# An expert network on Trainium2: from every expert for every token to tiles of tokens sorted by expert

## The chip, the cores and the metric

One core of one Trainium2 chip runs the whole kernel. The metric is the device time of one launch, in microseconds (us). TensorE multiplies matrices, VectorE and ScalarE work element by element, GpSimd (POOL in the profile) does elementwise work and issues indirect transfers, and SyncE (SP) issues the other transfers between DRAM and the on-chip memory.

## The reference

64 sequences of 81 tokens (49 image patches and 32 text tokens) of width 256 pass an embedding, causal attention with 16 heads, a mixture of attention heads (8 query experts, 2 per token) and a mixture of feed-forward experts. The last part is what the change touches:

```python
def _topk_gates(logits, k):
    top_vals, top_idx = jax.lax.top_k(logits, k)
    g = jax.nn.softmax(top_vals, axis=-1)
    onehot = jax.nn.one_hot(top_idx, logits.shape[-1], dtype=logits.dtype)
    return jnp.einsum('...k,...ke->...e', g, onehot)

def _moe_ffn(x, gate_w, w1, b1, w2, b2):
    gates = _topk_gates(x @ gate_w, KF)                                 # 16 experts, KF = 2
    h = jax.nn.relu(jnp.einsum('bsd,edh->bseh', x, w1) + b1)            # 256 to 128
    out = jnp.einsum('bseh,ehd,bse->bsd', h, w2, gates)                 # 128 to 256
    return out + jnp.einsum('bse,ed->bsd', gates, b2)
```

Everything is float32.

## The kernel before

The tokens go through in 16 groups (G) of four sequences, 324 tokens (GT), seen as three tiles (NT) of 108 (TT) where tokens lie on partitions. `loop` runs a body for g = 0, then a hardware loop for g = 1 to 14, then a body for g = 15. Each engine has its own program with the same stages: attention scores (`s1_scores`) with softmax and product over four sequences, output projection, two layer norms, the second attention with relative scores that go to DRAM and come back skewed (`rel_scratch`), its output, then the last norm and the expert logits. The front of group g + 1 (patches, embedding, first norm, queries, keys, values) is done within the body of group g.

The experts of group g run one iteration later, inside the body of group g + 1. They are cut into 32 units (UNITS): "up" e and "down" e for each of the 16 experts. `fill(n)` puts the next n units at places written out by hand in each engine's program. Every expert is computed for all 324 tokens, and the gates, zero for 14 of 16 experts, are multiplied into the hidden values. A unit has six float32r matmuls of 324 columns, because each operand is split into a high and a low part (w1_hi, w1_lo, xn2_hi, xn2_lo and so on); up has a seventh, bfloat16, that spreads one expert's gates over the partitions. VectorE splits w1 once, in group 0 (16 chunks that SyncE loads one by one), b2 once, the tokens and hidden values each time; ScalarE and POOL split w2 each time. Group 0 has no experts to fill with (`do_b` is false); those of group 15 come after its body. ScalarE stores each group's output.

On VectorE a chain of dependent steps is ordered by `step`, which lets an instruction signal and waits for it. On POOL the first work of a group's attention is `s1_less_max`, which subtracts the row maximum from the scores. The order of everything is the order in which it is written.

## Time and profile before

| | us |
|---|---|
| two timed runs | 2255.11 and 2297.96, median 2276.53 |
| the profiled execution, span from first to last instruction | 2275.1 |
| TensorE busy | 2136.5 |
| VectorE busy | 1187.6 |
| ScalarE busy | 944.9 |
| GpSimd busy | 592.6 |

The busy times are of the profiled execution, whose own time the page gives as its span; it lies 1.4 us under the median of the two runs. They overlap one another, and a matmul counts as busy until its modelled end, though the next has started by then.

### The profile page before, as it was taken

The page shows a single profiled execution, that of the slowest core. Times are in us where ns is not written, and L with a number is a line of the kernel's source. Part 1 is how long each engine was busy: PE and PEld are TensorE (multiplying, and loading weights), DVE is VectorE, ACT ScalarE, POOL GpSimd, SP SyncE. Part 2 cuts the span into 40 slices and gives each one's busy share as a digit, 9 for nine tenths or more (in the row PEclk, how much of TensorE's full clock was granted, in tenths as well). Part 3 has the DMA queues.
Part 4 walks back from the last instruction along what each step waited for, and adds up shares of the span by engine and source line. Part 5 has one row for each costly group of instructions (what it writes and reads, how often), then busy time and mean ns, then how long its engine had stood idle before and what let it go on. Part 6 is the DMA issues. An engine that isn't in the chain of part 4 may idle for free.

```text
span 2275.1 us, 38156 instructions
## 1 busy us (share of the span) xinstructions
PE 2136.5 (94%) x13376; PEld 1789.2 (79%) x13376; DVE 1187.6 (52%) x3105; ACT 944.9 (42%) x2225; POOL 592.6 (26%) x614
## 2 busy tenths in 40 slices
PE   6789999999999999999999999999999999999988
PEld 6668787787877878788787887878788787887866
DVE  3346553654546445553555546555554654546453
ACT  2234534444434344443445344444443444344333
POOL 2013221331313223231322313223231322313222
PEclk8679989999999899998989999998999989999998
DMA  3220200102010020200202011020200202010010
GB/s 123 68 58 2 56 10 18 48 1 57 8 43 22 1 58 7 56 10 1 64 1 56 10 36 30 1 58 7 56 10 9 56 1 56 10 40 12 1 45 12
DMA packets 115368, 69.24 MB, mean 30 GB/s; under 512 B 66269, under 2 KB 110438, under 8 KB 114834
## 3 DMA queue, kind: packets, MB, share of 16 engines
q1 hardware_dynamic: 113298, 61.58, 10.4%
q10 hardware_dynamic: 1920, 5.31, 0.7%
q8 instruction: 137, 2.24, 0.4%
q14 instruction: 13, 0.11, 0.0%
HBM read 34.69 MB, written 32.18 MB: 29 GB/s over the span
## 4 chain that ended last, share of the span: by engine, by line
issue 48%; PE 31%; POOL 13%; DVE 5%; DMA 1%; ACT 1%; SPq 1%; POOLq 0%; DVEq 0%; ACTq 0%
POOL w_lo L1032 5%; PE pa L718 3%; PE pa L551 3%; PE pa L574 2%; POOL scores_room L1046 2%; PE pa L643 2%; POOL sr L1069 2%; POOL sr L1021 2%; PE pa L659 2%; PE p_up L494 1%; PE pa L457 1%; PE pa L563 1%; PE pa L679 1%; PE p_acc L505 1%; POOL rstd L1015 1%
## 5 line engine op out<-in xcount | busy, mean ns | idle before, releaser
L830 ACT ACTIVATE hid_hi<-gated 128x324 fp32r<-128x324 f32 x256 | 121.0, 473 | 439.4 <-PE p_acc L508 362.7
L1032 POOL TENSOR_TENSOR w_lo<-ff_w,w_hi 128x256 fp32r<-128x256 f32 x256 | 199.0, 780 | 347.8 <-ACT w_hi L835 347.3
L1193 DVE SCALAR_TENSOR_TENSOR gated<-p_up,ff_b,gate 128x324 f32<-128x324 f32 x256 | 141.3, 552 | 199.5 <-PE p_up L496 194.3
L1046 POOL TENSOR_TENSOR scores_room<-scores_room,s2max 108x486 f32<-108x486 f32 x128 | 127.9, 999 | 318.1 <-DVE s2max L1250 318.1
L494 PE MATMUL p_up<-xn_hi,w_hi 128*128 128x324 f32 x512 | 193.4, 378 | 12.6 <-DVE gated L1193 12.6
L551 PE MATMUL pa<-qeT,sr 128*108 128x81 f32 x1536 | 184.7, 282 | 17.8 <-issue 14.6
L551 PEld LDWEIGHTS pa<-qeT,sr 128*108 128x108 f32 x1536 | 175.1, 195 | 26.6 <-issue 22.7
L505 PE MATMUL p_acc<-hid_hi,w_hi 128*128 128x324 f32 x512 | 194.1, 379 | 0.7 <-POOL w_lo L1032 0.5
L1069 POOL TENSOR_TENSOR sr<-sr,scores_room 108x486 f32<-108x486 f32 x48 | 65.3, 1361 | 455.7 <-DMA scores_room<-rel_scratch 455.7
L1015 POOL TENSOR_TENSOR rstd<-vareps,neg_half 108x3 f32<-108x3 f32 x64 | 54.5, 852 | 480.1 <-DVE vareps L1137 480.1
L718 PE MATMUL pa<-moa_ow,ctxT 128*108 128x256 f32 x768 | 175.2, 381 | 0.5 <-ACT ctxT L936 0.5
L507 PE MATMUL p_acc<-hid_hi,w_lo 128*128 128x324 f32 x512 | 168.0, 328 | 0.0
L1169 DVE SCALAR_TENSOR_TENSOR hid_lo<-gated,hid_hi 128x324 fp32r<-128x324 f32 x256 | 158.4, 619 | 17.9 <-ACT hid_hi L830 17.9
L508 PE MATMUL p_acc<-hid_lo,w_hi 128*128 128x324 f32 x512 | 167.5, 327 | 0.0
L496 PE MATMUL p_up<-xn_lo,w_hi 128*128 128x324 f32 x512 | 165.6, 323 | 0.0
L495 PE MATMUL p_up<-xn_hi,w_lo 128*128 128x324 f32 x512 | 165.0, 322 | 0.0
L659 PE MATMUL pa<-krel,qeT 128*108 128x242 f32 x768 | 163.5, 369 | 0.0
L574 PE MATMUL pa<-ctxT,p1T 81*81 81x17 f32 x2048 | 160.9, 226 | 0.5 <-ACT p1T L872 0.5
L574 PEld LDWEIGHTS pa<-ctxT,p1T 81*81 81x81 f32 x2048 | 160.0, 157 | 1.0 <-ACT p1T L872 0.8
L718 PEld LDWEIGHTS pa<-moa_ow,ctxT 128*108 128x108 f32 x768 | 130.3, 173 | 35.7 <-issue 5.9
L659 PEld LDWEIGHTS pa<-krel,qeT 128*108 128x108 f32 x768 | 131.5, 173 | 27.2
L1303 DVE COPY sr<-pa 108x484 f32<-108x484 f32 x64 | 42.4, 662 | 206.5 <-PE pa L659 206.5
(168 smaller groups left out, 4375.2 us busy)
## 6 DMA issues: line engine op xcount, KB each, us to landing
rel_scratch<-sr SPq DMA_DIRECT2D x64, 407.5 KB
xT<-x_in SPq DMA_DIRECT2D x16, 588.0 KB, 3.7
scores_room<-rel_scratch SPq DMA_DIRECT2D x128, 51.3 KB
out<-src ACTq DMA_DIRECT2D x16, 324.0 KB
scores_room<-rel_scratch SPq DMA_DIRECT2D x128, 34.2 KB
scores_room<-rel_scratch SPq DMA_DIRECT2D x128, 17.1 KB
hT<-txt_in SPq DMA_DIRECT2D x32, 64.0 KB, 2.0
gated<-ff_w_in SPq DMA_DIRECT2D x16, 128.0 KB, 2.2
```

What stands on the lines that cost most here:

```text
L494: mm(p_up[:, 0:GT], w1_hi[:, e, c, :], xn2_hi[:, c, :], start=(c == 0), stop=False)
L495: mm(p_up[:, 0:GT], w1_lo[:, e, c, :], xn2_hi[:, c, :], start=False, stop=False)
L496: last = mm(p_up[:, 0:GT], w1_hi[:, e, c, :], xn2_lo[:, c, :], start=False, stop=(c == DC - 1))
L505: mm(p_acc[m][:, 0:GT], w2_hi[:, e % 2, cols], hid_hi[:, e % 2, :], start=(e == 0), stop=False)
L507: mm(p_acc[m][:, 0:GT], w2_lo[:, e % 2, cols], hid_hi[:, e % 2, :], start=False, stop=False)
L508: last = mm(p_acc[m][:, 0:GT], w2_hi[:, e % 2, cols], hid_lo[:, e % 2, :], start=False, stop=False)
L551: last = mm(pa[2 * (b % 2) + c][0:PT, i * T:(i + 1) * T], q8[:, c, b, i * PT:(i + 1) * PT], kT[:, c, b * T:(b + 1) * T], start=True, stop= ...
L574: last = mm(pa[2 * (b % 2) + 1][0:T, h * (HD1 + 1):(h + 1) * (HD1 + 1)], p1T[:, h * T:(h + 1) * T], v_aug[:, b, h, :], start=True, stop=True)
L659: last = mm(pa[n % 4][0:PT, i * KW:(i + 1) * KW], qeT[:, b, (2 * j + i) * PT:(2 * j + i + 1) * PT], krel[:, b, :], start=True, stop=True)
L718: mm(dst, ctxT[:, e, t * TT:(t + 1) * TT], moa_ow[:, e, :], start=(e == 0), stop=False)
L1032: nc.gpsimd.tensor_tensor(w2_lo[:, e % 2, :], ff_w2[:, e, :], w2_hi[:, e % 2, :].bitcast(F32), ALU.subtract).then_inc(w2lo_pool.sem, 1)
L1046: nc.gpsimd.tensor_tensor(s1[:, b % 2, c], s1[:, b % 2, c], s1max[:, b % 2, c].unsqueeze(2).broadcast_to((PT, NP, T)), ALU.subtract).then_ ...
```

## The change

The experts leave the loop. In each group VectorE now finds the two best experts of each token and their gates, and marks them in `chosen2`. TensorE counts, with a triangular matrix (`before`) and one of ones (`every`), how many earlier tokens of the group chose each expert; with the running counts in `taken` this gives each choice a row (`slot`) in a DRAM buffer with a region of 8192 rows for each expert. POOL scatters the normalised tokens (`x2n`) to these rows by six indirect DMAs of 108 rows of 1 KB. The residual, gates, experts and slots of all groups stay on the chip (`base`, `all_gates`, `all_experts`, `all_slots`).

After the loop POOL writes 128 zero rows behind each region's last row (17 indirect DMAs), and VectorE works out which rows 96 tiles of 128 rows begin at. For each tile SyncE loads 128 tokens (128 KB) and the weights of its expert (128 rows of 769 numbers, 394 KB: w1, w2, b2 and b1 side by side), TensorE transposes and multiplies in plain float32, ScalarE applies the norm's scale and bias and the ReLU, VectorE adds b2, and SyncE stores the tile to a second DRAM buffer. Three tiles (DEPTH) are in hand at a time. Last, POOL gathers the two expert rows of each token by 96 indirect DMAs of 108 rows, VectorE weighs them and adds the residual, and SyncE stores the output, 48 pieces.

```diff
             loop(sp, body)
-            sp.wait_ge(out_free.sem, 16 * (G + 1))
             for b in range(NB):
                 sp.wait_ge(rel_out[b].sem, 16 * G)
             sp.wait_ge(gates_out.sem, 16 * G)
...
+            sp.wait_ge(plan_dve.sem, 1)
+            sp.wait_ge(scattered.sem, scattered.at(G, 0))
+            sp.wait_ge(padded.sem, padded.at(1, 0))
+            rows = []
+            for i in range(TILES + 2):
+                if i < TILES:
+                    s = i % DEPTH
+                    if i % 4 == 0:
+                        _, rows = nc.values_load_multi_w_load_instructions(
+                            tile_row_i[0:1, i:i + 4], engines=[mybir.EngineType.SP], min_val=0, max_val=EF * REGION)
+                    row = rows[i % 4]
+                    if i >= DEPTH:
+                        sp.wait_ge(xT_tile_ps.sem, i - DEPTH + 1)
+                    sp.dma_start(x_tile[:, s, :], x2_dram.ap()[bass.ds(row, TILE), :]).then_inc(x_tile_in[s].sem, 16)
+                    if i >= DEPTH:
+                        sp.wait_ge(y_tile_dve.sem, i - DEPTH + 1)
+                    sp.dma_start(w_tile[:, s, :], A["ff_w"][bass.ds((row >> 13) * 128, 128), :]).then_inc(w_tile_in[s].sem, 16)
+                if i >= 2:
+                    sp.wait_ge(y_tile_dve.sem, i - 1)
+                    sp.dma_start(y_dram.ap()[(i - 2) * TILE:(i - 1) * TILE, :],
+                                 y_tile[:, (i - 2) % DEPTH, :]).then_inc(y_tile_out[(i - 2) % DEPTH].sem, 16)
+            for t in range(G * NT):
+                sp.wait_ge(done_dve.sem, t + 1)
+                sp.dma_start(out[t // NT, :, t % NT, :], done[:, t % DEPTH, :]).then_inc(out_done[t % DEPTH].sem, 16)
+            for i in range(DEPTH):
+                sp.wait_ge(out_done[i].sem, 16 * len(range(i, G * NT, DEPTH)))
...
                 s1_scores(0, (0, 1))
-                if do_b:
-                    gates_transposed(gb)
-                s1_scores(1, (0,))
-                fill(1)
-                s1_scores(1, (1,))
-                fill(1)
+                s1_scores(1, (0, 1))
...
-                    fill(1)
...
-                fill(FILL_LN)
...
-                else:
-
-                    gb = g
-                    left = iter(UNITS)
-                    gates_transposed(gb)
-                    fill(2 * EF)
-                    b_end()
+
+
+                pe.wait_ge(chosen2_dve.sem, chosen2_dve.at(g, 1))
+                mm(p_acc[1][:, 0:(NT + 1) * EF], before[:, :], chosen2[:, :, :].rearrange("p n e -> p (n e)"),
+                   start=True, stop=False)
+                for t in range(NT):
+                    last = mm(p_acc[1][:, (t + 1) * EF:(NT + 1) * EF].rearrange("p (n e) -> p n e", e=EF), every[:, :],
+                              chosen2[:, t:t + 1, :].broadcast_to((TT, NT - t, EF)), start=False, stop=(t == NT - 1))
+                last.then_inc(rank_ps.sem, 1)
...
+            def turn(i):
+
+                pe.wait_ge(x_tile_in[i % DEPTH].sem, x_tile_in[i % DEPTH].at(i // DEPTH, 16))
+                if i >= 2:
+                    pe.wait_ge(xT_tile_act.sem, i - 1)
+                for c in range(DC):
+                    last = nc.tensor.transpose(pa[i % 2][:, c * TILE:(c + 1) * TILE],
+                                               x_tile[:, i % DEPTH, c * 128:(c + 1) * 128], ident[:, :])
+                last.then_inc(xT_tile_ps.sem, 1)
+
+            def up(i):
+
+                pe.wait_ge(w_tile_in[i % DEPTH].sem, w_tile_in[i % DEPTH].at(i // DEPTH, 16))
+                pe.wait_ge(xT_tile_act.sem, i + 1)
+                if i >= 2:
+                    pe.wait_ge(hid_act.sem, i - 1)
+                for c in range(DC):
+                    last = mm(pa[2 + i % 2][:, 0:TILE], w_tile[:, i % DEPTH, c * FH:(c + 1) * FH], xT_tile[:, i % 2, c, :],
+                              start=(c == 0), stop=(c == DC - 1))
+                last.then_inc(up_ps.sem, 1)
+
+            def down(i):
+
+                pe.wait_ge(hid_act.sem, i + 1)
+                if i >= 2:
+                    pe.wait_ge(y_tile_dve.sem, i - 1)
+                mm((p_up, p_gate)[i % 2][0:TILE, 0:D], hid[:, i % 2, :], w_tile[:, i % DEPTH, DC * FH:DC * FH + D],
+                   start=True, stop=True).then_inc(y_tile_ps.sem, 1)
+
+            for i in range(TILES + 2):
+                if i < TILES:
+                    turn(i)
+                if 1 <= i <= TILES:
+                    up(i - 1)
+                if i >= 2:
+                    down(i - 2)
...
+            for i in range(TILES + 1):
+                if i < TILES:
+
+                    act.wait_ge(xT_tile_ps.sem, i + 1)
+                    if i >= 2:
+                        act.wait_ge(up_ps.sem, i - 1)
+                    for c in range(DC):
+                        last = A_(xT_tile[:, i % 2, c, :], pa[i % 2][:, c * TILE:(c + 1) * TILE], ACT.Identity,
+                                  scale=ln2[:, 0, c:c + 1], bias=ln2[:, 1, c:c + 1])
+                    last.then_inc(xT_tile_act.sem, 1)
+                if i >= 1:
+
+                    act.wait_ge(up_ps.sem, i)
+                    if i >= 3:
+                        act.wait_ge(y_tile_ps.sem, i - 2)
+                    A_(hid[:, (i - 1) % 2, :], pa[2 + (i - 1) % 2][:, 0:TILE], ACT.Relu,
+                       bias=w_tile[:, (i - 1) % DEPTH, WROW - 1:WROW]).then_inc(hid_act.sem, 1)
...
                     queries1(g + 1)
-                else:
-                    gb = g
-                    left = iter(UNITS)
-                    fill(2 * EF)
+
+                pool.wait_ge(slot_dve.sem, slot_dve.at(g, 1))
+                nc.gpsimd.tensor_tensor(pool_pad[:, :], neg_half[:, 0:1], neg_half[:, 0:1], ALU.mult)
+                for t in range(NT):
+                    for k in range(2):
+                        nc.gpsimd.indirect_dma_start(
+                            out=x2_dram.ap(), out_offset=bass.IndirectOffsetOnAxis(ap=slot_i[:, 2 * t + k:2 * t + k + 1], axis=0),
+                            in_=x2n[:, t, :], in_offset=None).then_inc(scattered.sem, 16)
...
+            pool.wait_ge(pad_dve.sem, 1)
+            for e in range(EF + 1):
+                nc.gpsimd.indirect_dma_start(
+                    out=x2_dram.ap(), out_offset=bass.IndirectOffsetOnAxis(ap=pad_rows[:, e:e + 1], axis=0),
+                    in_=done_room[:, 0, :], in_offset=None).then_inc(padded.sem, 16)
+
+            pool.wait_ge(rows_dve.sem, 1)
+            pool.wait_ge(padded.sem, padded.at(1, 0))
+            for i in range(DEPTH):
+                pool.wait_ge(y_tile_out[i].sem, 16 * len(range(i, TILES, DEPTH)))
+            for t in range(G * NT):
+                if t >= DEPTH:
+                    pool.wait_ge(done_dve.sem, t - DEPTH + 1)
+                for k in range(2):
+                    nc.gpsimd.indirect_dma_start(
+                        out=y_got[:, t % DEPTH, k, :], out_offset=None, in_=y_dram.ap(),
+                        in_offset=bass.IndirectOffsetOnAxis(ap=y_rows[:, 2 * t + k:2 * t + k + 1], axis=0)
+                    ).then_inc(y_got_in[t % DEPTH].sem, 16)
...
+                dve.wait_ge(scattered.sem, scattered.at(g, 0))
+                normalise(g, moa_x, x2n, 5 if do_next else 4, norm_dve)
+                step(g, V.tensor_tensor(base[:, bass.ds(g * NT, NT), :], h_res[:, :, :], moa_x[:, :, :], ALU.add))
...
+                V.tensor_tensor(apart[:, :], top2[:, :, 1], top2[:, :, 0], ALU.subtract).then_inc(apart_dve.sem, 1)
+                for n in range(NT):
+                    last = V.max_index(index8[:, n, :], top2[:, n, :], lg[:, n * EF:(n + 1) * EF])
+                step(g, last)
+                step(g, V.tensor_copy(expert[:, :].rearrange("p (n k) -> p n k", k=2), index8[:, :, 0:2]))
+                step(g, V.tensor_tensor(pick[:, :, :], count[0:TT, :].unsqueeze(1).broadcast_to((TT, NT * 2, EF)),
+                                        expert[:, :].unsqueeze(2).broadcast_to((TT, NT * 2, EF)), ALU.is_equal))
...
+                V.tensor_tensor(chosen2[:, 0:NT, :], pair[:, :, 0, :], pair[:, :, 1, :], ALU.add).then_inc(chosen2_dve.sem, 1)
...
+                dve.wait_ge(rank_ps.sem, rank_ps.at(g, 1))
+                step(g, V.tensor_tensor(rank[:, :, :], p_acc[1][0:TT, 0:NT * EF].rearrange("p (n e) -> p n e", e=EF),
+                                        taken[0:TT, 0:EF].unsqueeze(1).broadcast_to((TT, NT, EF)), ALU.add))
+                V.tensor_tensor(taken[:, 0:EF], taken[:, 0:EF], p_acc[1][:, NT * EF:(NT + 1) * EF], ALU.add)
+                step(g, V.tensor_tensor(pair, pair, rank[:, :, :].unsqueeze(2).broadcast_to((TT, NT, 2, EF)), ALU.mult))
+                step(g, V.tensor_reduce(slot[:, :], pick[:, :, :], AX.X, ALU.add))
+                V.tensor_copy(all_slots[:, bass.ds(g * NT * 2, NT * 2)], slot[:, :])
+                V.tensor_copy(slot_i[:, :], slot[:, :]).then_inc(slot_dve.sem, 1)
...
+            V.tensor_tensor(pad_rows[:, :], taken[:, :], row_no[:, :].broadcast_to((128, EF + 1)), ALU.add)
+            V.memset(done_room[:, 0, :], 0.0).then_inc(pad_dve.sem, 1)
...
+            V.tensor_scalar(tile_row_i[:, :], tile_row[:, :], float(EF * REGION), None, ALU.min).then_inc(plan_dve.sem, 1)
...
+            for i in range(TILES):
+
+                dve.wait_ge(y_tile_ps.sem, i + 1)
+                if i >= DEPTH:
+                    dve.wait_ge(y_tile_out[i % DEPTH].sem, y_tile_out[i % DEPTH].at(i // DEPTH - 1, 16))
+                V.tensor_tensor(y_tile[:, i % DEPTH, :], (p_up, p_gate)[i % 2][0:TILE, 0:D],
+                                w_tile[:, i % DEPTH, DC * FH + D:DC * FH + 2 * D], ALU.add).then_inc(y_tile_dve.sem, 1)
...
+            for t in range(G * NT):
+
+                dve.wait_ge(y_got_in[t % DEPTH].sem, y_got_in[t % DEPTH].at(t // DEPTH, 32))
+                if t >= DEPTH:
+                    dve.wait_ge(out_done[t % DEPTH].sem, out_done[t % DEPTH].at(t // DEPTH - 1, 16))
+                then(V.scalar_tensor_tensor(half[:, t % 2, :], y_got[:, t % DEPTH, 0, :], all_gates[:, t, 0:1], base[:, t, :],
+                                            ALU.mult, ALU.add))
+                V.scalar_tensor_tensor(done[:, t % DEPTH, :], y_got[:, t % DEPTH, 1, :], all_gates[:, t, 1:2], half[:, t % 2, :],
+                                       ALU.mult, ALU.add).then_inc(done_dve.sem, 1)
```

The order of the instructions shows three places. First TensorE, at the start of a group's attention inside the hardware loop. Before (L551 the scores, `pa<-qeT,sr`; L489 to L496 the first expert's up unit):

```order
L551 MATMUL pa<-qeT,sr 108x81 [waits ones_dve,v_act]
L551 MATMUL pa<-qeT,sr 108x81 x5
L489 MATMUL p_gate<-g2Tb,sel 128x324 [waits g2T_act,x2_dve]
L494 MATMUL p_up<-xn_hi,w_hi 128x324
L495 MATMUL p_up<-xn_hi,w_lo 128x324
L496 MATMUL p_up<-xn_lo,w_hi 128x324
L494 MATMUL p_up<-xn_hi,w_hi 128x324
L495 MATMUL p_up<-xn_hi,w_lo 128x324
L496 MATMUL p_up<-xn_lo,w_hi 128x324
L551 MATMUL pa<-qeT,sr 108x81 x6
```

The same place now (L533 the scores, L545 the transposes of the softmax's result):

```order
L533 MATMUL pa<-qeT,sr 108x81 [waits ones_dve,v_act]
L533 MATMUL pa<-qeT,sr 108x81 x11
L541 ISA
L545 MATMUL pa<-ident,scores_room 81x108 [waits s1_exp]
L545 MATMUL pa<-ident,scores_room 81x108 x3
```

Nothing stands between the scores and the transposes that wait for the softmax (`s1_exp`) any more. Second POOL, at the end of the hardware loop's body. Before (L1015 the power of a norm, L1021 the next group's queries):

```order
L1015 TENSOR_TENSOR rstd<-vareps,neg_half 108x3 [waits var_dve]
L1019 ISA
L1021 TENSOR_TENSOR sr<-qeT,head_of 128x648 [waits qk_act]
L1021 TENSOR_TENSOR sr<-qeT,head_of 128x648 x3
L335 REGISTER_ALU
L335 COMPARE_AND_BRANCH
```

And now:

```order
L964 TENSOR_TENSOR rstd<-vareps,neg_half 108x3 [waits var_dve]
L968 ISA
L970 TENSOR_TENSOR sr<-qeT,head_of 128x648 [waits qk_act]
L970 TENSOR_TENSOR sr<-qeT,head_of 128x648 x3
L1012 TENSOR_TENSOR pool_pad<-neg_half 108x1 [waits slot_dve]
L1015 DMA x_scratch<-x2n,slot_i 131200x256 x6
L361 REGISTER_ALU
L361 COMPARE_AND_BRANCH
```

The six scatters (`x_scratch` is the token buffer) stand behind `slot` and ahead of the next body's `s1_less_max`. Third SyncE, behind the loop, where before there was only the last wait. Now, for one tile (`sr` holds the tiles' rooms, `y_scratch` is the result buffer):

```order
L431 TENSOR_LOAD tile_row_i
L431 ISA x8
L436 ISA [waits xT_tile_ps]
L436 DMA sr<-x_scratch 128x256
L439 ISA [waits y_tile_dve]
L439 DMA sr<-ff_w_in 128x769
L442 DMA y_scratch<-sr 128x256 [waits y_tile_dve]
```

The store at the end waits for the tile two before the loads just issued, and the next tile's loads stand behind it; the first two rows come with every fourth tile.

## Rows read from the trace of the kernel before

**Rows 1.** The page, part 1: busy time, share of the span, instructions.

```profile
PE 2136.5 (94%) x13376; PEld 1789.2 (79%) x13376; DVE 1187.6 (52%) x3105; ACT 944.9 (42%) x2225; POOL 592.6 (26%) x614
```

**Rows 2.** TensorE's timeline (start, us), then page part 5: busy, mean ns.

```profile
181.42 0.31 PE L495 MATMUL p_up<-xn_hi,w_lo 128*128 128x324 f32 x1
181.57 0.31 PE L496 MATMUL p_up<-xn_lo,w_hi 128*128 128x324 f32 x1
...
L496 PE MATMUL p_up<-xn_lo,w_hi 128*128 128x324 f32 x512 | 165.6, 323 | 0.0
```

**Rows 3.** TensorE's timeline: first scores of groups 0, 1, 15, two waits.

```profile
35.07 4.70 PE L551 MATMUL pa<-qeT,sr 128*108 128x81 f32 x48
...
49.66 2.45 PE L551 MATMUL pa<-qeT,sr 128*108 128x81 f32 x12 [1.68 <-DVE ctxT L1256]
...
60.25 2.45 PE L551 MATMUL pa<-qeT,sr 128*108 128x81 f32 x12 [1.48 <-DVE ctxT L1256]
...
176.60 2.42 PE L551 MATMUL pa<-qeT,sr 128*108 128x81 f32 x24
...
2093.01 2.42 PE L551 MATMUL pa<-qeT,sr 128*108 128x81 f32 x24
```

**Rows 4.** Busy time by stage: length, PE, PEld, DVE, ACT, POOL, granted clock, DMA.

```profile
35.10:176.60 141.50, 117.99 (x614) 95.44 (x613) 69.65 (x196) 41.22 (x87) 24.43 (x22) 0.73 0.20 57
176.60:2090.00 1913.40, 1834.12 (x11692) 1541.46 (x11691) 1024.38 (x2657) 822.13 (x1942) 518.57 (x532) 0.95 0.11 27
35.10:77.00 41.90, 36.83 (x274) 35.01 (x272) 26.38 (x58) 10.99 (x21) 7.99 (x8) 0.64 0.27 88
77.00:94.20 17.20, 8.06 (x27) 5.53 (x27) 8.60 (x37) 2.04 (x4) 1.70 (x2) 0.60 0.19 63
94.20:117.10 22.90, 22.90 (x105) 18.08 (x106) 4.26 (x26) 7.63 (x15) 0.00 (x0) 0.85 0.07 19
117.10:136.00 18.90, 11.78 (x56) 9.18 (x54) 10.18 (x19) 7.05 (x15) 5.75 (x5) 0.80 0.57 144
136.00:158.50 22.50, 22.17 (x81) 16.11 (x82) 4.55 (x10) 6.40 (x15) 1.00 (x1) 0.71 0.04 7
158.50:176.60 18.10, 16.25 (x75) 11.53 (x76) 15.68 (x49) 7.10 (x17) 7.98 (x6) 0.91 0.00 0
```

**Rows 5.** POOL's instructions: page part 5, then one line's minimum, median, maximum.

```profile
L1046 POOL TENSOR_TENSOR scores_room<-scores_room,s2max 108x486 f32<-108x486 f32 x128 | 127.9, 999 | 318.1 <-DVE s2max L1250 318.1
L1015 POOL TENSOR_TENSOR rstd<-vareps,neg_half 108x3 f32<-108x3 f32 x64 | 54.5, 852 | 480.1 <-DVE vareps L1137 480.1
...
L1021 POOL TENSOR_TENSOR sr<-qeT,head_of x64: 1262/1522/2033, 28.1 to 2090.0; 128x648 f32<-128x648 f32 x64
```

**Rows 6.** Timelines of POOL and VectorE around group 0's scores and logits.

```profile
37.82 1.00 POOL L1046 TENSOR_TENSOR scores_room<-scores_room,s2max 108x486 f32<-108x486 f32 x1 [4.79 <-DVE s2max L1250]
...
176.94 0.21 DVE L1235 TENSOR_TENSOR gates<-moa_x,grec 108x48 f32<-108x48 f32 x1
```

**Rows 7.** Transfers: page part 6 (KB, us to landing), then SyncE's issue.

```profile
xT<-x_in SPq DMA_DIRECT2D x16, 588.0 KB, 3.7
hT<-txt_in SPq DMA_DIRECT2D x32, 64.0 KB, 2.0
gated<-ff_w_in SPq DMA_DIRECT2D x16, 128.0 KB, 2.2
...
L367 SPq DMA_DIRECT2D xT<-x_in x15: 375/376/421, 73.2 to 1914.8; - x15
L367 SPq FUSED_REGOPS  x14: 51/51/52, 132.5 to 1914.6; - x14
```

**Rows 8.** Timelines of TensorE and VectorE in group 0, at the lower clock.

```profile
78.82 5.42 PE L605 MATMUL pa<-wproj,yT 128*108 128x256 f32 x12 [0.53 <-ACT yT L895]
...
84.28 0.42 DVE L1285 TENSOR_TENSOR h_res<-h_new,pa 108x256 f32<-108x256 f32 x1 [0.98 <-PE pa L605]
...
92.14 1.34 PE L413 MATMUL pa<-ident,normed_room 108*128 108x108 f32 x6 [7.90 <-DVE normed_room L1142]
...
98.70 1.70 PE L629 MATMUL pa<-moa_vw,nT 128*81 128x128 f32 x7
```

More of the change, by code:

```diff
@@ L13 @@
+import math
 from contextlib import ExitStack
-from itertools import islice
 import concourse.bass as bass
@@ L51 @@
 GATES_AT = 2
-FILL_LN, FILL_S2 = 8, 3
+REGION = 8192
+TILE = 128
+TILES = (2 * NSEQ * T + EF * (TILE - 1)) // TILE
+WROW = DC * FH + 2 * D + 1
+DEPTH = 3
 PIECES = [(e, q, (e * T + q) // PT, (e * T + q) % PT, min(T - q, PT - (e * T + q) % PT))
           for e in range(EA // 2) for q in range(T) if q == 0 or (e * T + q) % PT == 0]
-UNITS = ([("up", 0), ("up", 1)] + [u for e in range(2, EF) for u in (("up", e), ("down", e - 2))]
-         + [("down", EF - 2), ("down", EF - 1)])
 class Signal:
@@ L1078, in body @@
                 s2_sum(1)
[L1079 removed]
                 s2_less_max(1)
                 s2_sum(2)
[L1082 to L1090 removed]
+                s2_less_max(2)
+                s2_sum(3)
+                s2_less_max(3)
                 if do_next:
@@ L1392, in body @@
-                V.tensor_tensor(gparts[:, :, 2, :], gates2[:, :, :], gmid[:, :, :],
-                                ALU.subtract).then_inc(gparts_dve.sem, 1)
+                if not do_b:
+                    dve.wait_ge(w_ff.sem, W_FF)
+                    V.tensor_copy(before[:, :], before_f[:, :])
+                    V.memset(every[:, :], 1.0)
+                    V.memset(chosen2[:, NT, :], 0.0)
+                dve.wait_ge(scattered.sem, scattered.at(g, 0))
+                normalise(g, moa_x, x2n, 5 if do_next else 4, norm_dve)
@@ L1408, in _, with then @@
             loop(dve, body)
+            after = [0]
+            def then(ins):
+                after[0] += 1
+                ins.then_inc(plan_step.sem, 1)
+                dve.wait_ge(plan_step.sem, after[0])
+            V.tensor_tensor(pad_rows[:, :], taken[:, :], row_no[:, :].broadcast_to((128, EF + 1)), ALU.add)
+            V.memset(done_room[:, 0, :], 0.0).then_inc(pad_dve.sem, 1)
+            then(V.memset(zeros[:, :], 0.0))
+            then(V.tensor_scalar(shift[:, :], count[0:TT, :], float(REGION), None, ALU.mult))
@@ new lines, in _, with by_expert @@
+            then(V.tensor_tensor(tiles_f[:, :], taken[0:TT, 0:EF], shift[:, :], ALU.subtract))
+            then(V.tensor_scalar(tiles_i[:, :], tiles_f[:, :], float(TILE - 1), None, ALU.add))
+            then(V.tensor_scalar(tiles_i[:, :], tiles_i[:, :], 7, None, ALU.arith_shift_right))
+            then(V.tensor_copy(tiles_f[:, :], tiles_i[:, :]))
+            then(V.tensor_tensor_scan(tile_end[:, :], tiles_f[:, :], zeros[:, :], 0.0, ALU.add, ALU.add))
+            def by_expert(row):
+                return row.unsqueeze(1).broadcast_to((1, TILES, EF))
@@ new lines, in _ @@
+            pairs = G * NT * 2
+            then(V.tensor_tensor(onehot, count[0:TT, :].unsqueeze(1).broadcast_to((TT, pairs, EF)),
+                                 all_experts[:, :].unsqueeze(2).broadcast_to((TT, pairs, EF)), ALU.is_equal))
+            then(V.tensor_tensor(onehot, onehot, shift[:, :].unsqueeze(1).broadcast_to((TT, pairs, EF)), ALU.mult))
+            then(V.tensor_reduce(y_shift[:, :], onehot, AX.X, ALU.add))
+            V.tensor_tensor(y_rows[:, :], all_slots[:, :], y_shift[:, :], ALU.add).then_inc(rows_dve.sem, 1)
```

465 lines of the change are left out of this document (135 added, 330 removed).

## The prediction

> **What bounds the kernel now.** First the busy shares [rows 1]: TensorE is busy 94% of the span, VectorE 52%, ScalarE 42%. That looks like a TensorE bound, and the expert network is a large part of its matmuls, so leaving out 14 of 16 experts per token looks like a large gain. Two further views say what the experts really cost.
>
> The first is the spacing of the expert matmuls. One is shown as 0.31 us, but the next starts 0.15 us later [rows 2]: they overlap. Six lines of 512 each (one of them in [rows 2]) are 3072, or 192 for each of the 16 groups; at 0.15 us that is 29 us, with the 16 broadcasts of the gates some 32 us. From the second group's first score matmul to the sixteenth's there are (2093.01 - 176.60) / 14 = 136.9 us a group [rows 3], of which TensorE is busy 1834 / 1913 [rows 4], 131 us. So about 99 us of TensorE work a group remain without experts.
>
> The second is group 0. In the kernel before, the experts of group g run one iteration later, as fill between the pieces of group g + 1. Group 0 has nothing to fill with: its 141.5 us [rows 3, 4] are the bare chain, and it is *longer* than a filled group. The stages of rows 4 say why: the mean granted clock is 0.73 of full against 0.95 later, that is, much of the time on the lower of the two levels, 1.2 instead of 2.4 GHz, and TensorE is idle 9 of 17 us in the stage with the two layer norms (77.0 to 94.2) and 7 of 19 us in the stage in which the relative scores go to DRAM and back (117.1 to 136.0). The fill cost 32 us of TensorE and lay almost wholly in these gaps and in the doubled clock. That decides the forecast.
>
> **The change, part by part.** (1) *The loop without fill.* The order lists show that a loop iteration now has TensorE's order of group 0. I start from group 0's 141.5 us. It contains the splitting of w1 on VectorE, which goes: TensorE waited 1.68 and 1.48 us for VectorE there [rows 3], so 138.3 us for group 0. The other splits on VectorE (of b2, of the normalised tokens) lie beside the next group's projections, with which TensorE is busy 16.3 of the 18.1 us of the stage from 158.5 on [rows 4], and free nothing; without that cover they would be worth some 3 us.
>
> (2) *Ranking.* TensorE now waits for `chosen2` before the next group's scores. The chain to it from the logits is some eleven VectorE instructions of about 0.2 us [rows 6], 2.2 us, and the value products of the next group, which TensorE does meanwhile, cover that; what is left is four small matmuls, put at 0.8 us.
>
> (3) *The scatter in the loop.* Six indirect DMAs stand on POOL's queue ahead of the next group's `s1_less_max`, and wait for `slot`. No row shows an indirect DMA. Bounds: the shortest POOL instruction on a tile, 0.85 us [rows 5], below, since POOL has to read an index in each of 108 partitions; the whole way of a 128 KB transfer, 2.2 us [rows 7], above. Below nothing is excluded: the instructions are new and serial. I take 1.2 us, the middle of POOL's own rows (0.85 to 1.52). `slot` is written six VectorE instructions of 0.2 us after the ranks, so 1.2 us after the first score matmul; POOL is free 1.2 + 6 x 1.2 + 0.1 = 8.5 us after it. In group 0 its first subtraction began 37.82 - 35.07 = 2.75 us after it [rows 3, 6]. So the softmax starts 5.8 us later in every group but the first, and TensorE has no other work there. Groups 1 to 14: 138.3 + 0.8 + 5.8 = 144.9 us. The last has no next group's front: about 10 less (an estimate, from stage 158.5 to 176.6 of rows 4 without the next group's norm and projections), 135. The clock is the open part: if attention (35.1 to 77.0, clock 0.64, TensorE busy 36.8 us) ran at full clock it would save about 13 us a group; wholly at the lower level it would cost about 5. Bounds for a group: 130 (full clock there, DMA 0.85) and 156 (lower level, DMA 2.2).
>
> The loop so ends at 35.1 + 138.3 + 14 x 144.9 + 135 = 2337 us, where the old kernel stops at 2275.
>
> The Trainium skill, "DMA: Bandwidth & Descriptors" (Latency and other measured facts), gives about 1 us to the first byte for a DMA that GpSimd issues; no row here shows it; by it the whole sum would be about 40 us lower, near 3030.
>
> (4) *Before the tiles.* 6 scatters and 17 padding scatters on POOL, 23 x 1.2 = 28 us, and 2.2 us of landing; VectorE's plan (some 15 small instructions and four of 1536 elements) runs beside them. 30 us: 2367.
>
> (5) *The 96 tiles.* They are unrolled, and their number doesn't depend on the routing. They move 655 KB each, but I find a chain of waits before bandwidth. SyncE, after issuing tile j - 1's loads, waits until VectorE has finished tile j - 3, then stores it, then issues the load of x(j); and TensorE's order is turn(j), up(j - 1), down(j - 2). So VectorE's add for tile j - 2 stands behind x(j), which was issued after the add for j - 3: each tile pays one DMA latency and one pass of TensorE. In rows: the store's issue 0.4 (that of another load took 0.38 [rows 7]), x's 128 KB from release to landing 2.2, and some 0.2 behind the store; two transposes 0.45 (six took 1.34), up 1.0 (an f32 product runs as two pieces; it has four, and seven took 1.70), down 0.9 (two pieces, twelve took 5.42), all at the lower clock [rows 8], since TensorE would be busy 2.3 of 6 us; VectorE's add 0.42 [rows 8], handoffs 0.2. That is 5.8 us. Every fourth tile adds the load of four row numbers into registers, which no row shows: bounds 0.05 (a register operation) and 2.2 (a DMA) [rows 7]; I take 1 us, 0.25 a tile, because it reads memory. 6.0 us a tile, 576 us in all, and 5 to fill the pipe: 2948. Bounds: 4.3 a tile (TensorE at full clock, a landing of 2.0), and 7.2 (the landing is 3.7, that of the 588 KB load [rows 7], because w's 394 KB and the store share the queues).
>
> The same page and section has a floor of about 0.6 us for such a register load; by it the tiles take 10 us less.
>
> (6) *The gathers.* They begin when the last store has landed, 2.2 us; 96 indirect DMAs on POOL, 1.2 us each, 115; the last landing, two VectorE instructions, one store: 5. VectorE's work and the stores are hidden behind POOL. 2948 + 122 = 3070.
>
> What is removed at the end, the last group's own experts, is already out of this sum, since it counts from the start. The profiled execution of before spans 2275.1 us, 1.4 below the median of the two runs; a change within 2% is what a measurement of this kernel can't tell from none.
>
> **Rivals.** *A, TensorE is the bound and the change is faster.* If the loop ran at its TensorE floor of 99 us a group, and the tail at its lower bounds, the end would be 35 + 16 x 99 + 23 + 418 + 90 = 2150 us, 5% faster. It decides where 16 groups and 96 tiles together fall under 2090 us (2231, 2% below before, less some 140 of start, scatters and gathers): at 99 us a group, tiles under 5.3 us. For it: the 94%. Against it: group 0, the same order of TensorE, took 141.5. 2%, with 1% for a tie.
>
> *B, the clock holds.* With the routed loop's front denser than group 0 was, attention keeps the full clock and other stages gain too: 127 us a group, 16 x 18 = 290 less: 2780. For it: group 0's attention was stretched by the split waits, and the clock came back for a stretch when scores ran together. Against: there the instructions are the same transposes and 17-column matmuls, with a longer hole in front. 20%.
>
> *C, indirect DMAs are dear.* At 2.2 us each: 15 groups + 6, 119 others + 1.0: 3070 + 90 + 119 = 3280. 15%.
>
> *D, the tiles wait for transfers.* 7.2 us a tile: 3070 + 115 = 3185. For it: loads, weights and stores share queues; against: 128 KB landed in 2.2 us. 15%.
>
> **How the numbers follow.** The forecast itself has 47%: 3070 us, 35% slower. All cheap (130, 0.85, 4.3) gives about 2630, all dear (156, 2.2, 7.2) about 3470; both need three terms off in one direction, so the range of 8 in 10 goes from just under B to a little beyond C, 2730 to 3360. Slower by over 2%: 0.97, within 2% 0.01, faster 0.02.
>
> **What would show it.** In the profile after: from one group's first score matmul to the next's 145 us, a granted clock near 0.7 in the loop; POOL's first subtraction of a group 8.5 us after the first score matmul, behind six indirect DMAs; 96 tiles at an even 6 us, TensorE mostly waiting for x; 48 gather pairs at 2.4 us on POOL. The prediction is wrong if a group takes under 120 us (then the clock or the idle time of group 0 came from the splitting of w1), or if tiles overlap better than the chain through x allows.

## The result and the profile after

| | us |
|---|---|
| two timed runs after | 3183.17 and 3187.58, median 3185.38 |
| two timed runs before | median 2276.53 |
| ratio | 1.405, 95% interval 1.396 to 1.414 |
| span of the profiled execution after | 3181.3 |

The routed kernel is 40% slower. Ratios here and below are taken over fast runs alone (a run over 1.5% above the fastest of its kernel counts as slow), so they differ a little from the quotient of two medians. The time lies in the forecast's range, 115 us above its number. Term by term (the borders are the first scores of a group, the end of the last group on POOL, the first turn and the first gather, all in rows below):

| term | predicted, us | measured, us |
|---|---|---|
| head | 35.1 | 33.7 |
| group 0 | 138.3 | 149.7 |
| groups 1 to 14 | 14 x 144.9 | 14 x 151.2 |
| last group | 135 | 150.2 |
| scatter, padding, first loads | 30 + 5 | 38.8 |
| 96 tiles | 576 | 558.5 |
| gathers and end | 122 | 133.0 |

The loop is 115 us longer than forecast; the rest cancels to within 4 us. The page of the kernel after: busy time, then TensorE's busy share and granted clock in 40 slices:

```profile
PE 2158.6 (68%) x10624; PEld 1740.6 (55%) x10624; DVE 941.8 (30%) x2712; ACT 780.4 (25%) x1681; POOL 593.2 (19%) x583
...
PE   7878787878778787787887878697875234444310
PEclk7777676868686777777667777685866555555555
```

TensorE has 2752 matmuls fewer than in [rows 1] and is busy 22 us *longer*: more of what is left runs at the lower clock. Stage windows of after (us, busy time of PE, PEld, DVE, ACT, POOL, granted clock, DMA share, GB/s), to be laid beside [rows 4]:

```profile
183.47:235.00 51.53, 39.27 (x271) 37.85 (x269) 13.37 (x28) 11.12 (x21) 14.21 (x15) 0.61 0.05 14
183.47:2300.66 2117.19, 1677.88 (x8630) 1375.91 (x8627) 733.18 (x2170) 582.93 (x1218) 417.79 (x406) 0.73 0.10 26
...
2487.30:3043.00 555.70, 227.68 (x763) 159.77 (x764) 39.78 (x94) 112.46 (x287) 0.00 (x0) 0.50 0.38 113
```

In the loop the mean clock is 0.73, where the filled loop had 0.95; in the tiles it is 0.50, the lower level (1.2 GHz) throughout. TensorE's timeline at the starts of groups 0, 1 and 15, answering to [rows 3], and of the first tile (start, duration, idle time before and who ended it):

```profile
33.74 4.70 PE L533 MATMUL pa<-qeT,sr 128*108 128x81 f32 x48
...
42.39 1.01 PE L545 MATMUL pa<-ident,scores_room 108*81 108x108 f32 x4 [2.34 <-ACT p1T L831]
...
55.68 1.01 PE L545 MATMUL pa<-ident,scores_room 108*81 108x108 f32 x4 [2.14 <-ACT p1T L831]
...
183.47 4.76 PE L533 MATMUL pa<-qeT,sr 128*108 128x81 f32 x48
194.70 0.65 PE L545 MATMUL pa<-ident,scores_room 108*81 108x108 f32 x2 [6.46 <-ACT scores_room L826]
...
2300.66 4.76 PE L533 MATMUL pa<-qeT,sr 128*108 128x81 f32 x48
...
2489.72 0.69 PE L744 MATMUL pa<-ident,sr 128*128 128x128 f32 x2 [40.22 <-DMA sr<-x_scratch]
```

The 6.46 us wait is the scatter's, and was forecast. The 2.34 and 2.14 us waits for `p1T` were not. They are on ScalarE, here in group 0:

```profile
40.05 0.61 ACT L826 ACTIVATE scores_room<-scores_room 108x486 f32<-108x486 f32 x1 [0.66 <-POOL scores_room L979]
41.32 0.61 ACT L826 ACTIVATE scores_room<-scores_room 108x486 f32<-108x486 f32 x1 [0.66 <-POOL scores_room L979]
41.83 0.93 ACT L831 ACTIVATE p1T<-pa 81x432 f32<-81x432 f32 x2
```

The copy (L831) of sequence 0's first transposes, which TensorE had finished before 39, starts at 41.83, behind both exponentials (L826) of sequence 1. TensorE's third part of the transposes goes into the bank of the first and waits until ScalarE has copied that out. Who ended TensorE's waits, in total (us, times, longest):

```profile
PE pa L744 <- DMA sr<-x_scratch: 365.8, 96, 40.2
PE pa L458 <- DVE normed_room L1080: 126.8, 16, 7.9
PE pa L545 <- ACT p1T L831: 101.6, 48, 2.8
PE pa L545 <- ACT scores_room L826: 96.4, 16, 6.5
```

Those waits are three a group, 101.6 us in all. POOL's timeline: the scatter of group 0 and the subtraction behind it, the last group's end, the gathers:

```profile
184.88 0.19 POOL L1012 TENSOR_TENSOR pool_pad<-neg_half 108x1 f32<-108x1 f32 x1 [7.55 <-DVE slot_i L1282]
185.29 1.22 POOL L1015 DMA_INDIRECT x_scratch<-x2n,slot_i  x1 [0.21 <-issue]
186.81 0.99 POOL L1015 DMA_INDIRECT x_scratch<-x2n,slot_i  x1 [0.30 <-issue]
...
192.99 2.91 POOL L979 TENSOR_TENSOR scores_room<-scores_room,s2max 108x486 f32<-108x486 f32 x3
...
2450.89 0.19 POOL L1012 TENSOR_TENSOR pool_pad<-neg_half 108x1 f32<-108x1 f32 x1 [9.36 <-DVE slot_i L1282]
...
3048.26 1.05 POOL L1040 DMA_INDIRECT ctxT<-y_scratch,y_rows  x1 [563.87 <-DMA y_scratch<-sr]
3049.62 1.01 POOL L1040 DMA_INDIRECT ctxT<-y_scratch,y_rows  x1 [0.30 <-issue]
```

An indirect DMA is 0.99 us on POOL and the next starts 0.30 later: 1.29 apiece, 1.2 forecast. The first subtraction starts 9.5 us after the first scores (8.5 forecast). Last, two tiles on SyncE, TensorE and VectorE, and at the end a store and a load with the register load between them:

```profile
2702.66 0.42 DVE L1341 TENSOR_TENSOR sr<-p_gate,sr 128x256 f32<-128x256 f32 x1 [5.10 <-PE p_gate L764]
2703.12 0.33 SPq L442 DMA_DIRECT2D y_scratch<-sr  x1
2703.63 0.33 SPq L436 DMA_DIRECT2D sr<-x_scratch  x1
...
2705.78 0.69 PE L744 MATMUL pa<-ident,sr 128*128 128x128 f32 x2 [3.15 <-DMA sr<-x_scratch]
...
2708.21 0.42 DVE L1341 TENSOR_TENSOR sr<-p_up,sr 128x256 f32<-128x256 f32 x1 [5.12 <-PE p_up L764]
...
2714.20 0.33 SPq L442 DMA_DIRECT2D y_scratch<-sr  x1
2716.06 0.33 SPq L436 DMA_DIRECT2D sr<-x_scratch  x1
```

This is the predicted ring: add, store's issue, x's load, turn, up, down, add, 5.55 us; in every fourth tile the load of row numbers makes store to load 1.86 us instead of 0.51.

### The profile page after: what moved, and what is told of

It reads as the page before. It is cut to its first block, busy times and chain, and to the rows that moved or that the text cites. A ratio compares the mean times of both kernels' runs of the same rounds, so it can differ in the third digit from the quotient of the medians.

```text
span 3181.3 us, 31250 instructions
## 1 busy us (share of the span) xinstructions
PE 2158.6 (68%) x10624; PEld 1740.6 (55%) x10624; DVE 941.8 (30%) x2712; ACT 780.4 (25%) x1681; POOL 593.2 (19%) x583
## 4 chain that ended last, share of the span: by engine, by line
issue 42%; PE 25%; POOL 15%; DMA 9%; DVE 5%; SPq 2%; ACT 2%; POOLq 0%; DVEq 0%; ACTq 0%
DMA sr<-x_scratch 6%; POOL scores_room L979 4%; PE pa L630 4%; PE pa L614 4%; POOL x_scratch L1015 3%; POOL sr L970 3%; PE pa L755 3%; PE pa L744 2%; DMA ctxT<-y_scratch,y_rows 2%; PE pa L467 2%; POOL rstd L964 1%; PE p_up L764 1%; PE p_gate L764 1%; DVE sr L1341 1%; PE pa L600 1%
## 5 line engine op out<-in xcount | busy, mean ns | idle before, releaser
L545 PE MATMUL pa<-ident,scores_room 108*81 108x108 f32 x768 | 157.4, 367 | 198.0 <-ACT p1T L831 101.6
L556 PEld LDWEIGHTS pa<-ctxT,p1T 81*81 81x81 f32 x2048 | 286.1, 256 | 0.4
L556 PE MATMUL pa<-ctxT,p1T 81*81 81x17 f32 x2048 | 284.7, 295 | 0.0
L545 PEld LDWEIGHTS pa<-ident,scores_room 108*81 108x81 f32 x768 | 125.2, 231 | 219.1 <-ACT p1T L831 116.6
L533 PE MATMUL pa<-qeT,sr 128*108 128x81 f32 x1536 | 223.0, 323 | 0.0
L533 PEld LDWEIGHTS pa<-qeT,sr 128*108 128x108 f32 x1536 | 216.4, 238 | 0.1
L1040 POOL DMA_INDIRECT ctxT<-y_scratch,y_rows x96 | 95.9, 999 | 592.8 <-DMA y_scratch<-sr 563.9
L826 ACT ACTIVATE scores_room<-scores_room 108x486 f32<-108x486 f32 x128 | 77.8, 608 | 488.2 <-POOL scores_room L979 488.2
L945 ACT ACTIVATE sr<-pa,ln 128x128 f32<-128x128 f32 x192 | 77.5, 454 | 477.3 <-PE pa L744 477.3
L650 PE MATMUL pa<-p1T,v 81*128 81x324 f32 x256 | 161.7, 786 | 4.7 <-ACT p1T L875 4.6
L641 PE MATMUL pa<-ident,sr 108*81 108x108 f32 x384 | 82.6, 384 | 91.6 <-DVE sr L1204 91.6
L614 PE MATMUL pa<-nT,moa_qw 128*128 128x324 f32 x512 | 142.2, 436 | 0.0
```

The costliest lines, as they stand in the source:

```text
L533: last = mm(pa[2 * (b % 2) + c][0:PT, i * T:(i + 1) * T], q8[:, c, b, i * PT:(i + 1) * PT], kT[:, c, b * T:(b + 1) * T], start=True, stop= ...
L545: last = nc.tensor.transpose(pa[2 * (b % 2) + k % 2][0:T, i % 4 * PT:(i % 4 + 1) * PT], s1[:, b % 2, i // NP, i % NP, :], ident[0:PT, 0:PT])
L556: last = mm(pa[2 * (b % 2) + 1][0:T, h * (HD1 + 1):(h + 1) * (HD1 + 1)], p1T[:, h * T:(h + 1) * T], v_aug[:, b, h, :], start=True, stop=True)
L614: last = mm(pa[i][:, 0:GT], moa_qw[:, c, e, :], nT[:, c, :], start=(c == 0), stop=(c == DC - 1))
L650: mm(pa[2 + i][:, 0:4 * T], v2[:, b, :], p2T[:, 4 * i * T:4 * (i + 1) * T], start=True, stop=True).then_inc(ctx_ps.sem, 1)
L1040: nc.gpsimd.indirect_dma_start(out=y_got[:, t % DEPTH, k, :], out_offset=None, in_=y_dram.ap(), in_offset=bass.IndirectOffsetOnAxis(ap=y_r ...
```

## The experiments

Ratios are to the kernel before, with 95% intervals. A group's period is the mean from the second group's first scores to the sixteenth's, 136.9 us before [rows 3] and 151.2 after.

**ScalarE's order alone.** In the kernel before, ScalarE handled the exponentials of sequence b + 1 behind the copies of sequence b.

```diff
-                for b in range(2):
-                    s1_soft(b, (0, 1))
+                s1_soft(0, (0, 1))
                 for b in range(NB):
                     p1_out(b, (0, 1, 2))
-                    if b + 2 < NB:
-                        s1_soft(b + 2, (0, 1))
+                    if b + 1 < NB:
+                        s1_soft(b + 1, (0, 1))
```

> The routed kernel, with ScalarE's order in the attention put back: the exponentials of sequence b + 1 behind the copies of sequence b's transposes, not ahead of them. First theory: TensorE's three stalls of 2.1 to 2.35 us a group ahead of the third part of L545's transposes come from this order alone. They go: 3 x 2.2 x 16 = 105 us, so about 3080 us, a group from 151.2 to about 144.7. Rival: the stage is stretched by the low clock and by POOL and VectorE, and the wait moves to the next exponential: under 20 us less, 3165 or more.

Measured: 3010.84 us, ratio 1.325 (1.320 to 1.331), 175 us less than after. A group takes 140.7, group 0 139.7. ScalarE's timeline in group 0 and two stage windows of this kernel:

```profile
39.11 0.61 ACT L826 ACTIVATE scores_room<-scores_room 108x486 f32<-108x486 f32 x1 [0.65 <-POOL scores_room L978]
39.62 0.51 ACT L831 ACTIVATE p1T<-pa 81x432 f32<-81x432 f32 x1
40.40 0.94 ACT L831 ACTIVATE p1T<-pa 81x432 f32<-81x432 f32 x2 [0.27 <-PE pa L545]
41.24 1.09 ACT L826 ACTIVATE scores_room<-scores_room 108x486 f32<-108x486 f32 x2
```

```profile
173.75:214.00 40.25, 33.78 (x268) 32.37 (x265) 13.38 (x28) 11.10 (x21) 14.19 (x15) 0.68 0.06 18
...
173.75:2143.89 1970.14, 1613.87 (x8630) 1312.27 (x8627) 723.33 (x2170) 578.88 (x1218) 417.22 (x406) 0.75 0.11 28
```

The first copy starts 2.2 us earlier, and of the waits for `p1T`, 101.6 us before, little is left:

```profile
PE pa L545 <- ACT p1T L831: 4.3, 18, 0.2
```

The gain is larger than those waits: with the same 8630 matmuls TensorE is busy 64 us less in the loop, as the granted clock rises, 0.61 to 0.68 in the attention and 0.73 to 0.75 in the loop. The rival falls.

**The scatter alone.** POOL issues group g - 1's six scatters behind group g's eight score subtractions; the last group's follow the loop.

```diff
                 for b in range(NB):
                     s1_less_max(b, (0, 1))
+                if do_b:
+                    scatter(g - 1)
                 power(g, 2)
...
-                pool.wait_ge(slot_dve.sem, slot_dve.at(g, 1))
...
             loop(pool, body)
+            scatter(G - 1)
```

> The routed kernel, with POOL's six scatters of a group behind the next group's eight score subtractions instead of ahead of them. First theory: the scatter delays the softmax by about 6 us in groups 1 to 15, and nothing takes its place: 15 x 6 = 90 us less, about 3095. Rival: the idle time comes back elsewhere in the group (a lower clock, later waits), as group 0, which has no scatter ahead of it, took 149.7 us, only 1.5 less than the others: 22 us less, about 3160.

Measured: 3115.78 us, 1.373 (1.367 to 1.378), 70 us less, a group 146.7. TensorE's waits for `p1T` and for the exponentials:

```profile
PE pa L545 <- ACT p1T L831: 110.5, 48, 2.8
...
PE pa L545 <- ACT scores_room L826: 13.2, 29, 0.7
```

Of the 96.4 us wait 83 are gone, 9 come back as waits for `p1T`. The result is between the two theories, nearer to the first; with ScalarE's order right the same edit is worth more (8.0 a group, below).

**Two of three expert matmuls left out of the kernel before.**

```diff
-                                mm(p_up[:, 0:GT], w1_hi[:, e, c, :], xn2_hi[:, c, :], start=(c == 0), stop=False)
-                                mm(p_up[:, 0:GT], w1_lo[:, e, c, :], xn2_hi[:, c, :], start=False, stop=False)
-                                last = mm(p_up[:, 0:GT], w1_hi[:, e, c, :], xn2_lo[:, c, :],
+                                last = mm(p_up[:, 0:GT], w1_hi[:, e, c, :], xn2_hi[:, c, :],
```

and likewise for `p_acc`.

> The kernel before, with two of the three matmul passes of every expert product left out (the low halves of weights and inputs, so the experts are less exact), all waits and other engines as they were: 8 of 12 lines per expert and group less, at 0.15 us 19 us of TensorE a group. First theory: the experts lie in idle time and at the doubled clock and cost the group next to nothing; only the last group's own 16 experts are bare: 15 to 75 us less, 2200 to 2260. Rival, TensorE's work is the bound: 16 x 19 = 307 us less, about 1970.

Measured: 2271.54 us in the median of the runs that the ratio counts, ratio 1.002 (0.998 to 1.006). 128 matmuls a group are gone, and not a microsecond is gained, not even the 15 us at least that the first theory gave the last group's bare experts. What went with them is the clock: the mean over the run was 0.94 before and 0.82 here.

**12 of 16 experts left out of the kernel before.** The list of units ends after the fourth expert, for all engines.

```diff
-UNITS = ([("up", 0), ("up", 1)] + [u for e in range(2, EF) for u in (("up", e), ("down", e - 2))]
-         + [("down", EF - 2), ("down", EF - 1)])
+UNITS = ([("up", 0), ("up", 1)] + [u for e in range(2, EFU) for u in (("up", e), ("down", e - 2))]
+         + [("down", EFU - 2), ("down", EFU - 1)])
```

> The kernel before with 4 of 16 experts: the units of the other 12 are left out on all engines (their part of the output is missing), the gates and all else as they were. TensorE has 24 of 32 units less, at six lines of 0.15 us and the broadcast 24 us a group. First theory: the time that the experts gave back in idle gaps and in the granted clock goes with them; a group stays between 130 and 140, only the last group's bare experts save some 25 us: 2180 to 2270. Rival, expert work is on the path, on TensorE or through its waits: 16 x 24 = 390 us less, about 1890.

Measured: 2248.24 us, ratio 0.989 (0.982 to 0.997): 21 us less. From the sixteenth group's first scores to the end it takes 158.7 us, where the kernel before took 182.1: that is the last group's bare experts. A group takes 137.5, no less than with all 16. Its loop, from the second group's first scores to the sixteenth's:

```profile
173.29:2098.92 1925.63, 1665.73 (x9522) 1357.06 (x9521) 848.71 (x2343) 655.28 (x1442) 391.46 (x364) 0.81 0.10 26
```

TensorE has some 2170 matmuls less than in [rows 4] and VectorE is busy a sixth less; the clock falls from 0.95 to 0.81. With the clock falling as it does here, leaving three quarters of the experts' work out saves this 1% and no more. Rival A is closed.

**Unread matmuls where the units stood.** They multiply zeros, write to a bank that nobody reads at that point, and wait for nothing. They stand at 31 of the 32 units' places, so they are 186 a group, not 192.

```diff
+                def idle(n):
+                    for _ in range(6 * n):
+                        mm(p_up[:, 0:GT], idle_x[:, 0:128], idle_x[:, :], start=True, stop=True)
...
-                s1_scores(1, (0, 1))
+                s1_scores(1, (0,))
+                idle(1)
+                s1_scores(1, (1,))
+                idle(1)
...
+                idle(8)
                 pe.wait_ge(norm_dve.sem, norm_dve.at(g, 1))
```

> The routed kernel, with matmuls that nobody reads (128x324 in bfloat16, six for each of the 32 former units, 192 a group) at the places where the expert units stood on TensorE, without any wait. At the 0.15 us spacing of the expert matmuls this is 29 us of TensorE a group. First theory: they lie in idle time and raise the granted clock: the group stays within 5 us of 151.2, the granted clock in the loop goes from 0.73 to 0.85 or more, 3185 give or take 80. Rival: they come on top, up to 16 x 29 = 464 us more, 3400 to 3650.

Measured: 2929.24 us, 1.291 (1.284 to 1.298), *256 us less* than after, with 2976 matmuls more. A group takes 135.1. The loop:

```profile
165.57:2056.49 1890.92, 1714.34 (x11233) 1356.29 (x11231) 715.36 (x2170) 578.26 (x1218) 411.86 (x406) 0.92 0.11 29
```

The clock goes from 0.73 to 0.92. The first theory had the clock right and the gain too low by far. The Trainium skill, "TensorE: Matmul & The Clock Gate" (Part 1: The HAM clock gate), says that the throttled clock is the default and that activity releases it; by that rule useless work can shorten a kernel, and this run agrees, by 16 us a group.

**x one tile ahead.** SyncE's order becomes w(i), x(i + 1), store(i - 2).

```diff
+            row = load_x(0)
...
                     sp.dma_start(w_tile[:, i % DEPTH, :], A["ff_w"][bass.ds((row >> 13) * 128, 128), :]).then_inc(w_tile_in[i % DEPTH].sem, 16)
+                if i + 1 < TILES:
+                    row = load_x(i + 1)
                 if i >= 2:
                     sp.wait_ge(y_tile_dve.sem, i - 1)
```

> The routed kernel; in the 96 tiles SyncE issues the load of tile i + 1's tokens one step earlier, ahead of the store that waits for VectorE's add of tile i - 2. First theory, the prediction's chain: add, store's issue, x's load, turn, up, down, add in 5.85 us; with x ahead the next ring is the weights' load over two tiles, so a tile falls to 3.3 to 3.7 us: 96 x 2.3 = 220 us less, 2940 to 2990. Rival, the tiles' 655 KB go no faster than the 113 GB/s seen: no change, 3150 or more.

Measured: 2982.86 us, 1.311 (1.301 to 1.322). The tiles in one window:

```profile
2498.70:2842.50 343.80, 213.29 (x754) 150.76 (x755) 39.53 (x93) 109.77 (x284) 0.00 (x0) 0.56 0.60 181
```

95 tile steps in 343.8 us are 3.62 a tile, at 181 GB/s instead of 113. The ring was the bound, not the transfers.

**Unread matmuls in the tiles.**

```diff
                 if i >= 2:
                     down(i - 2)
+                for _ in range(12 if i < TILES else 0):
+                    mm(p_acc[0][:, 0:GT], idle_x[:, 0:128], idle_x[:, :], start=True, stop=True)
```

> The routed kernel with 12 unread matmuls (128x324, bfloat16) a tile on TensorE, behind down of each tile, where it waits 3.1 to 3.8 us for x. First theory: they raise the granted clock from 0.50, and the chain's TensorE part (turn 0.69, up and down 1.06 each, part of it overlapping) gets up to 1.1 us shorter: a tile 4.8 us, about 3085 to 3130. Rival: the clock stays at 0.50, the matmuls take 12 x 0.27 = 3.2 us and stand in the way: 3185 to 3220.

Measured: 3109.73 us, 1.369 (1.358 to 1.380). The tiles:

```profile
2496.30:2968.00 471.70, 312.92 (x1893) 217.21 (x1894) 39.51 (x93) 102.85 (x284) 0.00 (x0) 0.92 0.44 132
```

4.97 us a tile instead of 5.8, at a clock of 0.92: TensorE's share of the ring got shorter, as the first theory had it.

**Together.** The three repairs (ScalarE's order, late scatter, x ahead):

> The routed kernel with three edits: ScalarE's order put back, the scatter behind the score subtractions, x one tile ahead. First theory, they are separate: 3185 - 174 - 70 less the gain of x ahead (about 220) = 2720, a group about 136. Rival: the first two gain through the same clock, and only the larger remains: a group stays near 140.7, about 2790.

Measured: 2677.63 us, 1.177 (1.168 to 1.187), a group 132.7: 508 us less than after, where the single gains add up to 447. The order and the scatter were in each other's way: the late scatter gave 4.5 us a group with the order wrong and gives 8.0 with it right. With the unread matmuls in the loop:

> The kernel with those three edits and, beside them, the unread matmuls at 31 former places of expert units in the loop (186 a group). First theory, the matmuls help by the clock: a group falls by 8 or more, to 122 to 128, 150 us less than without them, about 2570. Rival: in the routed kernel they helped only by lying ahead of the stalls that the other edits have removed by now: the time is as without them or up to 16 x 28 = 450 us longer.

Measured: 2527.75 us, 1.112 (1.103 to 1.121), a group 123.1. With eight of them a tile as well:

> The routed kernel with all edits together: ScalarE's order, the late scatter, x one tile ahead, unread matmuls in the loop and eight a tile in the tail. First theory: with x ahead a tile of 3.6 us waits for loads issued by turns with the stores; TensorE's part of that ring (0.69 + 1.06 + 1.06 at the clock of 0.57) shortens with the clock, a tile 3.2, 40 us less than 2528: about 2490. Rival: the tile is bound by its transfers, and the time stays at 2528 or rises by up to 50 as the unread matmuls stand in the way. Either way it is slower than the kernel before.

Measured: 2483.94 us, 1.094 (1.086 to 1.102). The loop with the three repairs:

```profile
172.87:2030.57 1857.70, 1569.61 (x8630) 1267.23 (x8627) 730.42 (x2170) 574.59 (x1218) 419.34 (x406) 0.78 0.11 29
```

The loop with the unread matmuls beside them:

```profile
159.43:1883.34 1723.91, 1630.36 (x11234) 1304.14 (x11231) 716.50 (x2170) 573.73 (x1218) 414.89 (x406) 0.97 0.12 32
```

The loop and the tiles of the kernel with everything, 3.2 us a tile:

```profile
154.69:1874.60 1719.91, 1626.93 (x11233) 1302.36 (x11231) 724.46 (x2170) 574.08 (x1218) 415.74 (x406) 0.97 0.12 32
2033.00:2338.10 305.10, 233.43 (x1513) 165.30 (x1514) 39.50 (x93) 101.31 (x284) 0.00 (x0) 0.98 0.67 205
```

Even so it is 9% slower than the kernel before. Its tiles begin at 2033 us, 242 before the old kernel's span ends (2275.1); the tiles take 305, and the gathers and the end 140. No run here beats the kernel before with the whole output.

## Why the prediction was right or wrong

*What bounds the kernel: right, with a limit.* The prediction read group 0 as the bare chain and the experts as nearly free. Leaving out two thirds of their matmuls changed nothing, leaving out 12 experts gave 1%, and putting useless matmuls back into the routed loop made it faster. The 94% busy of TensorE [rows 1] was no bound: with 12 experts out the clock in the loop fell from 0.95 to 0.81, and what was left took longer. The limit is that with the clock held up the experts' work does have a price. With the repairs and the unread matmuls a group takes 123.1 us, 13.8 less than the 136.9 before, with nearly as many matmuls in the loop (11234 against 11692). Which part of the experts' work those 13.8 us are, no run separates.

*The loop without fill, part (1): the step that failed.* "The order lists show that a loop iteration now has TensorE's order of group 0. I start from group 0's 141.5 us" holds for TensorE alone. ScalarE's order had changed beside it, two exponentials ahead instead of one. Predicted 138.3 for group 0, measured 149.7; with the order put back 139.7. In groups 1 to 14 the order costs 10.5 us, more than the whole miss of 6.3; in all 175 us, where the loop was 115 over. So part of the rest was forecast too dear: with the order right a group takes 140.7 against 144.9.

*The number came closer than its steps, and that is luck.* With the order right and the scatter out of the way (the run with the three repairs) a group takes 132.7 us, where the forecast had 138.3 + 0.8 = 139.1. Group 0 was no exact stand-in: in that run it took 136.9. Taken in this order, the scatter then adds 8.0 (5.8 forecast) and ScalarE's order 10.5 (nothing forecast): 6.4 too much and 12.7 too little leave the 6.3. That rival D's number, 3185, is the measured time is luck as well, since its tiles of 7.2 us did not come.

*The last group*, put at 10 us less than the others: measured 150.2 against 151.2. TensorE's last output products in the group before and in the last group:

```profile
2286.34 0.68 PE L685 MATMUL pa<-moa_ob,nT 8*108 8x256 f32 x2
...
2437.79 0.68 PE L685 MATMUL pa<-moa_ob,nT 8*108 8x256 f32 x2
```

From there a loop group needs 13.6 us to the next first scores (2300.66), and the last group 12.4 to its scatter (2450.89). The next group's projections, which the forecast subtracted, only covered the chain of norm, logits, choice and slot, and that chain takes nearly as long without them.

*Ranking, part (2): hidden, as said, and cheaper.* The ranking matmuls start at 183.36 and the scores at 183.47, 0.1 us for 0.8.

*The scatter, part (3): mechanism right.* Delay of the first subtraction 9.5 us (8.5), TensorE's wait 6.46. Moved out of the way the scatter gives 4.5 us a group with ScalarE's order wrong and 140.7 - 132.7 = 8.0 with it right; forecast 5.8. On the queue it costs 1.29 us apiece (1.2), and it landed after 2.7 us in the median. The Trainium skill's 1 us to the first byte ("DMA: Bandwidth & Descriptors", Latency and other measured facts) gave a sum near 3030 when taken as the price on the queue. The trace has 1.29 us there, and no run shows the first byte by itself.

*Before the tiles, part (4):* 38.8 us for 35. The 23 indirect DMAs took 33.1 (28 forecast), four of them 1.5 to 2.5 us instead of 1.

*The clock.* Forecast near 0.7, measured 0.73. Rival B (2780) fell, and the runs with unread matmuls show what it would have needed: work in the gaps.

*The tiles, part (5): mechanism right.* The ring is the predicted one: 5.8 us against 6.0, and it opened at the place named. By their own terms the bounds of a tile are 4.6 and 7.5 us, not 4.3 and 7.2; 5.8 lies inside both pairs. The register load every fourth tile costs 1.86 - 0.51 = 1.35 us (taken as 1), but the reason given for it, that it reads memory, explains the smaller part. SyncE's rows have 0.30 us for the load in the median; the four register operations behind it are 0.15 each:

```profile
L431 SPq FUSED_REGOPS  x96: 147/147/169, 2486.5 to 3021.3; - x96
L431 SPq TENSOR_LOAD <-tile_row_i x24: 295/300/502, 2485.9 to 3020.2; - x24
```

The Trainium skill, "DMA: Bandwidth & Descriptors" (Latency and other measured facts), has a floor of about 0.6 us for such a load. The trace's 0.30 us lies below it, and the measured number decides. Rival D fell: the transfers took 181 GB/s and 205 when asked to.

*Gathers, part (6): mechanism right*, 1.29 us apiece for 1.2: 9 of the 11 us over. Rival C (2.2) fell.

What stays open: how the 10.5 us that ScalarE's order costs divide between waiting and clock. Of the 147 us that the fourteen groups gained, 64 are TensorE's busy time and 83 its idle time. But the two act on each other: with the unread matmuls in the loop, at a clock of 0.92 and with the order still wrong, the waits for `p1T` were 26.6 us instead of 101.6, in part because unread matmuls stand in that very place. No run changed the order alone at a clock held up.

## What to carry to other kernels

Before taking work out of a filled kernel, look for a stretch that runs without the filler: if it is no shorter, taking the filler out gains little by itself and can cost clock. When a change removes filler, compare the order of *every* engine, not only of the bound one, since an exponential moved ahead of a copy turns into a wait. Price a routed version first by its serial tail, gather and scatter on one queue included.
